# Attention and mixture-of-experts layer on eight cores: where the key rates are applied, the order of the opening loads, and the number of probability slots

## The edit

Four things. The rates of keys of tiles 2 to 15 are multiplied into that tile's cosine and sine tables (four broadcasts and a product over 512 columns in place of one over 128), so that their projections now wait for the tile's rate, and their exponentials have the constant scale 1.0; tiles 0 and 1 keep the rate in the exponential. The opening loads have another order, and each waits for the landing of the one two before it. There are four probability slots in place of three. The order of work is reckoned anew, with other assumed durations, the latent projections placed behind the first query group, and the first values directly behind the keys of their tile.

```diff
--- before.py
+++ after.py
@@ -34,10 +34,11 @@
 NXT = 16
 NXB = 4
 NKV = 5
-NPB = 3
+NPB = 4
 NQS = 5
 NAT = 10
 NWR = 8
+NRAW = 2
 PITCH = 4612
 LEAD = 516
 NPIECE = 24 * NEXP
@@ -56,6 +57,9 @@
 KEYU = [n for n, x in enumerate(UNITS) if x[0] == "key"]
 KEYN = {u: n for n, u in enumerate(KEYU)}
 
+OPENING = [("WL", 0, 0), ("XL", 0), ("WL", 1, 0), ("XL", 1), ("WL", 0, 1), ("XL", 2), ("WL", 1, 1), ("XL", 3),
+           ("WL", 2, 0), ("LL",), ("WL", 2, 1), ("WO",)]
+
 SEGS = [(i, p, j) for i in range(NTILE) for p in range(NPAIR) for j in range(2 * i + 2)]
 SEGN = {x: n for n, x in enumerate(SEGS)}
 
@@ -96,61 +100,63 @@
 
     land = 3000
 
-    opening = [("WL", 0, 0), ("XL", 0), ("WL", 0, 1), ("XL", 1), ("WL", 2, 0), ("WL", 1, 0), ("XL", 2), ("XL", 3),
-               ("WL", 1, 1), ("WL", 2, 1), ("LL",), ("WO",)]
-    for n, x in enumerate(opening):
-        put(x, "POOL", 6000 if x[0] == "LL" else 1100, *([(opening[n - 1], 0)] if n else []))
-        if x[0] in ("WL", "WO"):
-            put(("load", *x), "DMA", 5600 if x[0] == "WL" else 11200, (x, 1000))
+    for n, x in enumerate(OPENING):
+        put(x, "POOL", 2700 if x[0] == "LL" else 900, *([(OPENING[n - 1], 0)] if n else []), *([(("load", *OPENING[n - 2]), 100)] if n >= 2 else []))
+        if x[0] != "XL":
+            put(("load", *x), "DMA", {"WL": 7000, "WO": 14000, "LL": 2000}[x[0]], (x, 1000))
     for a in range(NXT):
         out = [(("KP+", a - NXB, 3, 1), 0), (("VP+", a - NXB, 3, 1), 0), (("QP+", (a - NXB) // 4, 3, 1), 0)] if a >= NXB else []
         if a >= NXB:
             put(("XL", a), "POOL", 1100, *out)
-        put(("load", "XL", a), "DMA", 5600, (("XL", a), 1000))
+        put(("load", "XL", a), "DMA", 7000, (("XL", a), 1000))
         for b in range(4):
             m = 4 * a + b
             put(("XS", m), "SP", 60, *([(("ST", m - 2), 100)] if m >= 2 else []))
-            put(("load", "XS", m), "DMA", 1500, (("XS", m), 500))
+            put(("load", "XS", m), "DMA", 1800, (("XS", m), 500))
             put(("ST", m), "DVE", 1500, (("load", "XS", m), 2000))
         put(("CL", a), "SP", 120, *([(("KE", a - NXB, 3, 1), 100), (("RBE", a - NXB), 100)] if a >= NXB else []))
+        put(("load", "CL", a), "DMA", 900, (("CL", a), 500))
         put(("RS", a), "ACT", 600, (("ST", 4 * a + 3), 150))
 
-    fill("LK", (), 300, ("LKE",), "DVE", 200, (("LL",), land))
     for hf in range(2):
-        fill("LV", (hf,), 900, ("LVE", hf), "DVE", 900, (("LL",), land))
-    for hf in range(2):
-        for w in (0, 2, 1):
-            fill("CM", (w, hf), 1750, ("CE", w, hf), "DVE", 4400, (("load", "WL", w, hf), 2000))
+        for w in (0, 1, 2):
+            fill("CM", (w, hf), 1850, ("CE", w, hf), "DVE", 4400, (("load", "WL", w, hf), 2000))
+
+    PF = 1850
 
     def kq(a, g):
         for s in range(2):
-            fill("KP", (a, g, s), 1740, ("KE", a, g, s), "DVE", 1320 if s == 0 else 2200,
-                 (("load", "XL", a), 2000), (("CE", 0, g // 2), 0), (("CL", a), 1500))
+            fill("KP", (a, g, s), PF, ("KE", a, g, s), "DVE", 1320 if s == 0 else 2200,
+                 (("load", "XL", a), 2000), (("CE", 0, g // 2), 0), (("load", "CL", a), 2000),
+                 *([(("RBE", a), -1)] if a >= NRAW else []))
         put(("KS", a, g), "POOL", 2200, (("KE", a, g, 1), 100))
 
     def qq(i, g):
         for s in range(2):
-            fill("QP", (i, g, s), 1740, ("QE", i, g, s), "DVE", 1320 if s == 0 else 2200,
+            fill("QP", (i, g, s), PF, ("QE", i, g, s), "DVE", 1320 if s == 0 else 2200,
                  (("load", "XL", 4 * i + 3), 2000), (("CE", 2, g // 2), 0), (("RBE", 4 * i + 3), -1))
         put(("QS", i, g), "POOL", 2200, (("QE", i, g, 1), 100))
 
     def vv(a, hf):
         for tb in range(4):
             engine, ns = ("ACT", 600) if a < 8 else ("DVE", 680)
-            fill("VP", (a, tb, hf), 1740, ("VE", a, tb, hf), engine, ns,
+            fill("VP", (a, tb, hf), PF, ("VE", a, tb, hf), engine, ns,
                  (("load", "XL", a), 2000), (("CE", 1, hf), 0), (("RS", a), -1))
         put(("VS", a, hf), "POOL", 1100, (("VE", a, 3, hf), 100))
 
     for i in range(4):
         ts = [4 * i + n for n in range(4)]
         for a in ts:
-            fill("RB", (a,), 250, ("RBE", a), "DVE", 450, (("RS", a), 150), (("CL", a), land),
-                 more=[(("QE", i - 1, 3, 1), 100)] if i else [])
+            fill("RB", (a,), 300 if a < NRAW else 890, ("RBE", a), "DVE", 450 if a < NRAW else 1700, (("RS", a), 150), (("load", "CL", a), 2000),
+                 *([(("QE", i - 1, 3, 1), 100)] if i else []))
         for a in ts:
             kq(a, 0)
+            vv(a, 0)
         qq(i, 0)
-        for a in ts:
-            vv(a, 0)
+        if i == 0:
+            fill("LK", (), 300, ("LKE",), "DVE", 200, (("load", "LL"), 2000))
+            for hf in range(2):
+                fill("LV", (hf,), 900, ("LVE", hf), "DVE", 900, (("load", "LL"), 2000))
         for g in (1, 2):
             for a in ts:
                 kq(a, g)
@@ -166,8 +172,8 @@
         if s >= NKV:
             io, po, jo = SEGS[s - NKV]
             old = [(("A", NUMBER["key", io, po, 8 * jo + 6]), 0)]
-        need = [(("KS", 2 * j + n, p // 2), 3000) for n in range(2)]
-        need += [(("VS", 2 * j + n, p // 4), 3000) for n in range(2)]
+        need = [(("KS", 2 * j + n, p // 2), 5000) for n in range(2)]
+        need += [(("VS", 2 * j + n, p // 4), 5000) for n in range(2)]
         put(("SL", s), "SP", 120, *old, *need)
         put(("load", "SL", s), "DMA", 2300, (("SL", s), 500))
     for P in range(NTILE * NPAIR):
@@ -176,11 +182,11 @@
         if P >= NQS:
             io, po = divmod(P - NQS, NPAIR)
             old = [(("S", NUMBER["key", io, po, 16 * io + 14]), 0)]
-        put(("QL", P), "SP", 60, (("QS", i, p // 2), 3000), *old)
+        put(("QL", P), "SP", 60, (("QS", i, p // 2), 6000), *old)
     before = [None, None]
     for u, (kind, i, p, kb) in enumerate(UNITS):
         n = TT - first_col(u)
-        ns = 170 + 1.43 * n
+        ns = 170 + 1.67 * n
         cost = [(("QL", 8 * i + x), land) for x in (range(p, p + 4) if kind == "lat" else [p])]
         if kind == "key":
             cost.append((("load", "SL", seg_of(u)), 3000))
@@ -196,7 +202,7 @@
             more = []
             if kind == "key" and KEYN[u] >= NPB:
                 more = [(("A", KEYU[KEYN[u] - NPB]), 100)]
-            put(("E", u, h), "ACT", ns, (("S", u), -1 if HALVES[u] == (0, 1) and h == 0 else 120), *more)
+            put(("E", u, h), "ACT", ns + (100 if kind == "key" and (kb + h) // 4 < NRAW else 0), (("S", u), -1 if HALVES[u] == (0, 1) and h == 0 else 120), *more)
             before[h] = ("E", u, h)
             if kind == "key" and kb >= 16 * i:
                 put(("M", u, h), "DVE", 250, (("E", u, h), 120))
@@ -219,7 +225,7 @@
         i, tb = divmod(b, 4)
         put(("XR", b), "SP", 60, *([(("XM", b - 2), 0), (("X2S", b - 2), 4000)] if b >= 2 else [(("NM", 4), 0)]))
         for hf in range(2):
-            fill("OP", (b, hf), 1740, ("OE", b, hf), "DVE", 700, (("load", "WO"), 2000),
+            fill("OP", (b, hf), PF, ("OE", b, hf), "DVE", 700, (("load", "WO"), 2000),
                  *[((("NM", 8 * i + p)), 120) for p in range(NPAIR)], more=[(("XR", b), land)])
         put(("XN", b), "DVE", 1700, (("OE", b, 1), 0))
         put(("X2S", b), "SP", 60, (("OE", b, 1), 150))
@@ -661,6 +667,14 @@
                 g.reg_mov(bound, 2 * OWN - 1)
                 for x in order["POOL"]:
                     kind = x[0]
+                    if x in OPENING[2:]:
+                        old = OPENING[OPENING.index(x) - 2]
+                        if old[0] == "XL":
+                            g.wait_ge(S[f"ld_x{old[1]}"], 16)
+                        elif old[0] == "LL":
+                            g.wait_ge(S["ld_l"], 80)
+                        else:
+                            g.wait_ge(S[f"ld_w{old[1]}{old[2]}"], 16)
                     if kind == "XL":
                         a = x[1]
                         if a >= NXB:
@@ -818,7 +832,9 @@
                 elif kind == "RB":
                     a = x[1]
                     pe.wait_ge(S["a_rate"], nth["RS", a])
-                    pe.matmul(fbank(x)[:, 0:128], rate[:, a, 0:1].broadcast_to([128, 128]), ident_f).then_inc(S["p_rb"], 1)
+                    for tb in range(1 if a < NRAW else 4):
+                        m = pe.matmul(fbank(x)[:, 128 * tb:128 * (tb + 1)], rate[:, a, tb:tb + 1].broadcast_to([128, 128]), ident_f)
+                    m.then_inc(S["p_rb"], 1)
                 elif kind in ("KP", "KP+"):
                     a, gq, s = x[1:]
                     first = ("KP", a, gq, s)
@@ -1067,9 +1083,10 @@
                             a.wait_ge(S["p_a"], nth["A", KEYU[KEYN[u] - NPB]])
                         out = prob[:, KEYN[u] % NPB, h, :, cols(u)]
                         t = (kb + h) // 4
-                        if p == 0 and (kb + h) % 4 == 0:
```

(17 more changed lines are left out.)

## The program it belongs to

```python
# x: (2, 8192, 1024) float32
x = x + attn(layernorm(x), Wq, Wk, Wv, lat_k, lat_v, W_lk, W_lv, W_out)
x = x + ffn(layernorm(x), Wg, W1, W2, W3)

def attn(x):                        # 16 heads of 64
    q, k = rope((x @ Wq)), rope((x @ Wk)); v = x @ Wv
    lk, lv = lat_k @ W_lk, lat_v @ W_lv      # 8 latent keys and values, seen by all queries
    k_full, v_full = concat([k, lk]), concat([v, lv])
    # causal by pages of 16 tokens: key s is seen by query t if s < (t // 16 + 1) * 16
    scores = where(mask, q @ k_full.T / 8, -inf)
    return softmax(scores) @ v_full @ W_out

def ffn(x):                         # 8 experts of width 2048, the best 2 for each token
    top_vals, top_idx = top_k(x @ Wg, 2)
    weights = softmax(top_vals) at top_idx, 0 elsewhere
    return sum(weights[e] * ((silu(x @ W1[e]) * (x @ W2[e])) @ W3[e]) for e in range(8))
```

## Where the time went without the edit

| | before |
|---|---|
| median of 3 runs | 2679.03 us (2670.69 to 2680.53) |
| profiled execution, its own time | 2679.51 us |
| span of the profiled core | 2677.7 us (the cores: 2618.8 to 2677.7) |
| TensorE matmul busy | 2146.5 us, 80% |
| ScalarE busy | 1646.6 us, 61% |
| VectorE busy | 1133.0 us, 42% |
| exponentials of keys, L1073, 1280 of them | 1164.2 us busy together |
| mean granted TensorE clock | 0.918 |

### One profiled run, no edit

The page is one execution under the profiler, slowest core; times in us unless marked ns, Lnnn a source line. Parts: engine busy times, 40 slices in busy tenths (PEclk is TensorE's granted clock), DMA queues, the critical chain, the costliest instruction groups (busy, mean ns, idle before and its releaser), DMA issues. The chain is left out here.

```text
span 2677.7 us, 65906 instructions; the slowest of 8 cores (2618.8 to 2677.7 us)
## 1 busy us (share of the span) xinstructions
PE 2146.5 (80%) x28212; PEld 1447.8 (54%) x28220; DVE 1133.0 (42%) x2044; ACT 1646.6 (61%) x1942; POOL 363.9 (14%) x522
## 2 busy tenths in 40 slices
PE   1377848799698898999897777766989999999970
PEld 0134424344344444444444444435989999999970
DVE  1476746634335433344430000044554464346436
ACT  0014627189586697889799999941545555565540
POOL 2011110211000201010110000003211111111105
PEclk8699979999899999999998878986999999999995
DMA  9646776435534436333444222215878888888889
GB/s 167 110 131 202 219 168 184 153 95 125 120 102 131 120 108 148 99 103 108 146 109 123 72 65 72 65 59 130 161 140 143 141 146 138 135 151 142 148 238 302
DMA packets 151184, 362.64 MB, mean 135 GB/s; under 512 B 32496, under 2 KB 47216, under 8 KB 148720
## 3 DMA queue, kind: packets, MB, share of 16 engines
q0 software_dynamic: 72128, 189.57, 37.0%
q1 hardware_dynamic: 78768, 168.86, 21.1%
HBM read 412.66 MB, written 71.57 MB: 181 GB/s over the span
## 5 line engine op out<-in xcount | busy, mean ns | idle before, releaser
L1073 ACT ACTIVATE prob<-ps,rate 128x1024 bf16<-128x1024 f32 (+3 forms) x1280 | 1164.2, 999 | 169.1 <-PE ps L882 150.8
L882 PE MATMUL ps<-qsl,kseg 64*128 64x512 bf16 (+3 forms) x2560 | 435.4, 367 | 143.3 <-ACT prob L1073 119.1
L1388 DVE TENSOR_TENSOR hid<-hid,ps 128x1024 bf16<-128x1024 bf16 x256 | 312.7, 1221 | 317.8 <-ACT hid L1095 317.8
L1095 ACT ACTIVATE hid<-ps 128x1024 bf16<-128x1024 f32 x256 | 262.0, 1023 | 271.4 <-PE ps L1003 271.4
L902 PEld LDWEIGHTS ps<-vseg,prob 128*128 128x128 bf16 x8704 | 319.3, 100 | 151.4 <-issue 104.9
L902 PE MATMUL ps<-vseg,prob 128*128 128x65 bf16 x8704 | 389.9, 198 | 11.4 <-DVE prob L1197 11.2
L882 PEld LDWEIGHTS ps<-qsl,kseg 64*128 64x128 bf16 x2560 | 119.3, 93 | 438.9 <-ACT prob L1073 222.8
L1197 DVE TENSOR_TENSOR prob<-prob,mask_sb 128x256 bf16<-128x256 bf16 x512 | 141.7, 287 | 483.7 <-ACT prob L1073 476.8
L829 PE MATMUL ps<-xb,wk_sb 128*128 128x512 bf16 x1024 | 262.7, 395 | 47.5 <-DVE rot_sb L1180 24.1
L997 PE MATMUL ps<-xtm,ring 128*128 128x0 bf16 x4096 | 273.6, 220 | 22.8 <-DVE xtm L1370 12.8
L1003 PE MATMUL ps<-xtm,ring 128*128 128x0 bf16 x4096 | 273.2, 220 | 0.0
(11 more groups left out here) (156 smaller groups left out, 1402.6 us busy)
## 6 DMA issues: line engine op xcount, KB each, us to landing
ring<-wuvy POOLq DMA_DIRECT2D x192, 512.0 KB, 6.6
vseg<-v_scr SPq DMA_DIRECT2D x160, 260.0 KB, 3.9
kseg<-k_scr SPq DMA_DIRECT2D x160, 256.0 KB, 3.1
xs<-xr SPq DMA_DIRECT2D x64, 512.0 KB, 5.8
v_scr<-vsb POOLq DMA_DIRECT2D x32, 520.0 KB, 4.7
xb<-xt POOLq DMA_DIRECT2D x16, 1024.0 KB, 26.8
k_scr<-rot_sb POOLq DMA_DIRECT2D x128, 128.0 KB, 4.6
x<-xr SPq DMA_DIRECT2D x16, 512.0 KB, 3.6
```

The lines of the kernel that those rows point to most:

```text
L882: m = pe.matmul(pS[h][:, hd, cols(u)], kseg[64 * hd:64 * (hd + 1), s % NKV, k0:k0 + 128], qsl[64 * hd:64 * (hd + 1), P % NQS, cols(u)])
L1073: a.activation(out, pS[h][:, :, cols(u)], AF.Exp, scale=scale).then_inc(S["a_exp"], 1)
L1095: a.activation(hid[:, c, h, :, :], ps[2 * (v % 2)][:, :, :], AF.Silu).then_inc(S["a_si"], 1)
L1388: v.tensor_tensor(part, part, ps[2 * (u % 2) + 1][:, :, :], ALU.mult).then_inc(S["d_h"], 1)
```

## On the chip

The edit saved 4.8% of the run time.

The kernel after takes 0.9518 of the time before, 95% interval 0.9469 to 0.9566: some 129 us less, about 2551 us. Two executions took 2544.36 and 2553.57 us, the four before 2670.69 to 2682.48 us.

The account below looks back on a forecast made before the run. The prediction took waits to bound the kernel up to about 300 us, TensorE to be nearly full in the middle, and ScalarE from 1300 us. Sum: 2679 - 45 - 25 + 10 = 2619 us, range 2565 to 2675 us.

Parts of the forecast that it names:

- 25 us for the exponentials: Attention: exponentials of key tiles 2 to 15 lose their per-row scale; at most 50 us, TensorE's spare time allowing about half.
- 45 us for the opening: Opening: key and value projections fill TensorE's 55 us wait for latent loads; 45 us of it reach the start of attention.
- The rival that the prediction named: Opening: GpSimd, waiting between loads, holds back key stores, keys wait for late statistics; about 2700 us; slower given 0.10.
- The rate tables: VectorE: four rate columns broadcast and a longer table product for 14 tiles, 2 us each, mostly beside other work; costs 10 us.
- The slot: Attention: the fourth probability slot helps to keep the gain of the exponentials; no term of its own.

## Review

### Why the prediction was wrong: right direction, less than half the gain

The forecast was 2619 us, 60 us less than before, with 2565 to 2675 us as its range. The kernel took about 2551 us (2544 and 2554), 129 us less. The main cause of the measured gain is two things of like size: exponentials without a per-row scale, which are worth about 60 us, and stores of keys that no longer stand behind all opening loads in GpSimd's queue, worth 47 us in the kernel after. Two terms of the forecast failed: 25 us for the exponentials, and 45 us for the opening with the reason given for it.

**The exponentials: right mechanism, a term of 25 us that measured 60.** The forecast saw that an exponential lasts 1107 ns with a key's rate as its per-partition scale and 1023 ns with a constant one, took "part of the 84 ns" to be hidden because the engine overlaps its instructions, and came to at most 50 us for some 600 exponentials. Nothing is hidden: with the constant scale put alone into the kernel before, the pace from start to start fell from 0.996 to 0.913 us and the kernel by 60 us; with the rate put back into the kernel after, the pace was 0.996 again and the kernel took 59 us more. The pace fell by 83 ns, as much as the medians of the durations. The Trainium skill (ScalarE: Activation LUTs, What ACT_TABLE_LOAD costs) states that each per-partition pointer operand adds about 93 ns, and that activations back to back overlap by about 93 ns. On the price the trace is within 10 ns of it, with 83 ns in the pace and 84 to 89 in the durations. The overlap of the records was larger here, and not the same in both: where the stream is full, median duration less pace is 1139 - 996 = 143 ns with a rate and 1256 - 913 = 343 without.

The term was then cut by half, for want of spare time on TensorE, and this is where most of it was lost. It was read from 1100 to 1500 us, with 8.3 us spare in the first 200 us and 35.6 in the second. The first stretch is nearly full, but the second had room for the whole price: 84 ns for each of its 194 ScalarE instructions are 16 us, an estimate from these rows. With the constant scale alone in the kernel before, only 7 us had been gained when query tile 2 began (the queries come in four tiles, 0 to 3), 12 more came in its 384 exponentials, and 45 in the 512 of query tile 3: 45 / 512 = 88 ns each, the full price. There the projections run out (the last one starts at 1388 us in the kernel before), TensorE has time left, and ScalarE sets the pace up to its last exponential at 1763.5 us. The forecast read no spare time behind 1500 us. The windows show it (kernel before, 1500 to 1620 and 1620 to 1800 us: the length, then the busy time of TensorE, its weight loads, VectorE, ScalarE and GpSimd, and TensorE's granted clock):

```profile
1500.00:1620.00 120.00, 91.71 (x1156) 51.30 (x1156) 12.01 (x38) 115.46 (x124) 0.00 (x0) 0.82 0.24 70
1620.00:1800.00 180.00, 131.89 (x1583) 72.54 (x1581) 37.47 (x112) 144.43 (x165) 0.00 (x0) 0.87 0.20 63
```

ScalarE is busy for 115.5 of 120 us, and then for 144.4 of 180, although its exponentials end 143 us into that stretch.

**The opening: a term of 45 us that came out at about 60, for another reason.** The step said that TensorE's 55 us wait for the latent loads would be filled, and that 45 us of it would reach the start of attention. With only that wait taken away, by issuing the small loads first, the kernel before took the same time (2671 and 2675 us, against 2666 to 2676): VectorE then waited 47 us for the store of its first key group. The store had been issued at 46 us behind 16 opening transfers, and it was waited for until about 111 us, when the last of them landed. In the kernel before the first two key stores took 57.7 us to land as a median, and all 128 of them 4.6 us. The new order, reckoned when the program is built, puts stores between the loads, and that removed most of this wait: 10 us of it are left. With all loads issued first again, and every other order kept, VectorE waited 49 us for the store and the kernel took 47 us more. The waits from load to load, which the change states, do nothing by themselves: without them, in the same order, the kernel took 2553 and 2555 us. They only moved the stores forward in the order that was reckoned with them. The Trainium skill (DMA: Bandwidth & Descriptors, Two DMAs through the same engine are not ordered) states that descriptors of one queue of one engine start in order, which agrees with a 128 KB store that VectorE waited for until 64.7 us after its issue, behind loads issued earlier.

The rival that the prediction named, key stores held back in GpSimd's queue, was the right object with the wrong sign: they were already held back before (57.7 us to land, as above), and the change set them free.

Nor did the gain reach "the start of attention" as the step had it: the first exponential starts 26 us earlier and the third head pair of query tile 1 57 us.

**The rate tables: a cost of 10 us that stays open.** VectorE is busy for 11.6 us more than before, of the estimated 28 (14 tiles at 2 us). No run took this cost by itself, so its share of the path stays open.

**The slot: no term, rightly, and no help either.** The forecast gave the fourth slot no time of its own but let it help to keep the gain of the exponentials. With three slots the kernel took 2536 us (one execution), and its exponentials started within 5 us of the times with four.

**What stays open.** The two measured parts make 107 of 129 us, and by the start of the last exponential 64 and 48 of 131. The 47 us have a wide interval of their own (the ratio behind them runs from 0.959 to 0.980), so the size of the rest, about 20 us, is uncertain too. It may belong to the rest of the reckoned order (values behind keys, latents behind queries) and to how the parts act together; it was not tried apart. The place of the stores was only taken back in the kernel after, and not put alone into the kernel before; nor were the latent projections put back in front in the kernel after. A version of the kernel after with all rates in the exponentials and its order reckoned anew was not tried either.

### What to carry to other kernels

Before a wait is counted as a gain, ask what stands right behind it: here the third key group's buffer needed a store that sat in the same queue as the opening loads, and taking the visible 55 us wait away by itself gave nothing. A small store whose landing frees a buffer should be issued ahead of bulk loads of the same queue. When an engine issues one kind of instruction back to back, take its price from start to start, since recorded durations overlap. A change of that pace is worth the number of instructions that this engine bounds, so look for the start of the last of them first.

### What the runs showed of the hardware that was not expected

- A per-partition scale in place of a constant costs ScalarE 83 to 84 ns for each exponential in a full stream (0.996 against 0.913 and 0.912 us from start to start for 128x1024). In the same stream the median recorded duration is 1139 ns with the scale and 1256 without, so the durations there point the wrong way.
- A store of 128 KB issued by GpSimd at 45.8 us was waited for until 110.5 us, with 12 MB of opening loads ahead of it in the same queue, all issued by 16.6 us; the last load landed at 109.9 us.
